# Router logits as extra columns of three products, and the merged stage written out in nine batches

### Which function is being tuned?

```python
deg = jnp.maximum(segment_sum(ones, dst, num_segments=6250), 1.0)
xn = _layernorm(x)                                           # 6250 nodes x 256
x = x + gnn(xn, ..., src, dst) + mix(xn)                     # 200000 edges; 8 heads
# gnn: c_s * (xn @ W_lm) + c_x * (segment sums / sqrt(deg)) @ W_lo
# mix: (q @ context * D_inv) @ Wproj + bproj
x = x + ffn(_layernorm(x))
# ffn: logits = xt @ Wr + br; the two best of 8 experts, weights from their softmax
#      each expert: layer norm, 256 -> 1024, gelu, 1024 -> 256
```

### What was edited?

`nodes` computes 16 more columns beside the values: the messages' part and the rows' own part of the logits; ScalarE copies them out, once a tile. `prepare` centres the router's weights and multiplies the message weights by them; at the end of `nodes` ten small products and five copies do the same for the output and projection weights. In `update` the product with the folded context has 288 columns for 256, the four node products 72 for 64 each, and the turning of the new rows, its copy and the router's product are gone; VectorE adds the four groups of eight columns of each tile. Four passes of VectorE over the extra columns of all tiles stand at the head of `update`. The steps of all engines are written out, without a loop. The batches are nine, of 4, 6, 7, 7, 7, 7, 5, 3 and 3 tiles, for eight, of 8, 8, 8, 8, 8, 3, 3 and 3; the product of ranks has two buffers, and the block table is computed after the last places. A tile's scatters are placed at most one tile to a step.

```diff
+LO = MUL + E
...
+            dve.wait_ge(columns, 1)
+            v.scalar_tensor_tensor(K.w_rc[:, :, :], p_router[:, 0:E].unsqueeze(1).to_broadcast([P, 2, E]), -1.0 / D,
+                                   K.w_r[:, :, :], ALU.mult, ALU.add).then_inc(centred, 1)
...
+            pe.wait_ge(router_in, 16)
+            for h in range(2):
+                x = nc.tensor.matmul(p_router[:, 0:E], K.ones[:, :], K.w_r[:, h, :], start=h == 0, stop=h == 1)
+            x.then_inc(columns, 1)
...
+                a.copy(K.z[:, bass.ds(n, 1), :].rearrange("p a z -> p (a z)"), ps_v[:, D:D + 2 * E])
...
+            act.wait_ge(onto, 1)
+            a.copy(K.w_lo[:, 1:4, MUL:], ps_T[:, E:4 * E].rearrange("p (g e) -> p g e", g=3))
+            a.copy(K.w_lo[0:MUL, 0, MUL:], ps_T[0:MUL, 0:E])
+            a.activation(K.w_lo[MUL:P, 0, MUL:], ps_T[MUL:P, 0:E], ACT.Identity, scale=1 / math.sqrt(3.0))
+            a.copy(K.w_pr[:, :, :], ps_T[:, 4 * E:6 * E].rearrange("p (h e) -> p h e", h=2))
+            a.copy(K.b_pr[:, :], ps_T[:, 6 * E:7 * E])
...
-                t.matmul(ps_v[:, 0:D], xa, K.w_kvT[:, 0, D:2 * D], start=True, stop=False)
-                t.matmul(ps_v[:, 0:D], xb, K.w_kvT[:, 1, D:2 * D], start=False, stop=True).then_inc(c["values"], 1)
+                t.matmul(ps_v[:, 0:D + 2 * E], xa, K.w_kvT[:, 0, D:], start=True, stop=False)
+                t.matmul(ps_v[:, 0:D + 2 * E], xb, K.w_kvT[:, 1, D:], start=False, stop=True).then_inc(c["values"], 1)
...
+            pe.wait_ge(c["xnT"], NT)
+            pe.wait_ge(onto_in, 16 * 3)
+            for g in range(4):
+                t.matmul(ps_T[:, g * E:(g + 1) * E], w_loT[:, g, :], K.w_rc[:, g // 2, :], start=True, stop=True)
+            for h in range(2):
+                for j in range(2):
+                    t.matmul(ps_T[:, (4 + h) * E:(5 + h) * E], w_proj[:, j, h * P:(h + 1) * P], K.w_rc[:, j, :],
+                             start=j == 0, stop=j == 1)
+            for j in range(2):
+                z = t.matmul(ps_T[:, 6 * E:7 * E], b_rows[:, j, :], K.w_rc[:, j, :], start=j == 0, stop=j == 1)
+            z.then_inc(onto, 1)
...
-SIZES = [8, 8, 8, 8, 8, 3, 3, 3]
-LOOPED = 4
-LOOP_END = 42
-ROUTING = 22
-LOOPED_TILES = sum(SIZES[:LOOPED + 1])
+SIZES = [4, 6, 7, 7, 7, 7, 5, 3, 3]
...
-        def in_steps(eng, end, body, turns=None, rolled=None):
-
-            known = lambda s: lambda behind: done_at.index(s - behind) if s - behind in done_at else None
-            for s in range(first_step, 10):
-                body(s, s % MOST, known(s))
-            with eng.Fori(0, (LOOP_END - 10) // MOST) as i:
-                if turns is not None:
-                    turns.append(i)
-                for j in range(MOST):
-                    body(i * MOST + (10 + j), (10 + j) % MOST,
-                         lambda behind, j=j: None if (2 + j - behind) % MOST else i + (2 + j - behind) // MOST)
-                if turns is not None:
-                    turns.clear()
-                    rolled()
-            for s in range(LOOP_END, end):
-                body(s, s % MOST, known(s))
...
+        scatters_at = {}
+        for n in range(NT):
+            b = batch_of[n]
+            s = max(done_at[b] + 4, max(scatters_at, default=0) + 1)
+            scatters_at.setdefault(s, []).append((b, n - FIRSTS[b]))
+
+        def batch_at(s, behind):
+            return done_at.index(s - behind) if s - behind in done_at else None
...
+                    z = i * SIZES[b] + j
+                    g.indirect_dma_start(out=K.slots_d, out_offset=bass.IndirectOffsetOnAxis(ap=where_i[b % 2][:, z:z + 1], axis=0),
+                                         in_=rows[:, i, FIRSTS[b] + j, :], in_offset=None, bounds_check=NROW - 1,
+                                         oob_is_err=True).then_inc(scattered[b % 2], 16)
+
+            for s in range(max(scatters_at) + 1):
+                b = batch_at(s, 0)
+                if b is not None:
+                    powers(b)
+                for b, j in scatters_at.get(s, []):
+                    scatter(b, j)
...
-                    t.matmul(ps_o[k][:, 0:D], share[k][:, h * P:(h + 1) * P], fold[:, h, :], start=h == 0, stop=False,
+                    t.matmul(grouped(ps_o[k]), share[k][:, h * P:(h + 1) * P], fold[:, h, :, :], start=h == 0, stop=False,
                              skip_group_check=True)
                 pe.wait_ge(c["midT"], n + 1)
                 for g in range(4):
-                    z = t.matmul(ps_o[k][:, g * MUL:(g + 1) * MUL], midT[k][:, g * P:(g + 1) * P],
-                                 (K.w_lo0 if g == 0 else K.w_lo1)[:, :], start=False, stop=True, skip_group_check=True)
+                    z = t.matmul(ps_o[k][:, g * LO:(g + 1) * LO], midT[k][:, g * P:(g + 1) * P], K.w_lo[:, g, :],
+                                 start=False, stop=True, skip_group_check=True)
                 z.then_inc(c["out"], 1)
-
-            def turn_x2(n, k):
-                pe.wait_ge(c["x2"], n + 1)
-                if n >= 2:
-                    pe.wait_ge(c["raw"], n - 1)
-                for h in range(2):
-                    z = t.transpose(ps_x[k][:, h * P:(h + 1) * P], K.x2[:, n, h * P:(h + 1) * P], K.ident[:, :])
-                z.then_inc(c["x2_turned"], 1)
-
-            def logits(n, k):
-                pe.wait_ge(c["xT"], n + 1)
-                for h in range(2):
-                    z = t.matmul(ps_x[k][:, D:D + E], xT[k][:, h * P:(h + 1) * P], w_rc[:, h, :],
-                                 start=h == 0, stop=h == 1)
-                z.then_inc(c["logits"], 1)
...
+                t.matmul(ps_o[1][:, h * D:(h + 1) * D], ctxT[:, h, :], K.w_projT[:, h, :], start=True, stop=True)
+            for h in range(2):
+                z = t.matmul(ps_l[:, h * E:(h + 1) * E], ctxT[:, h, :], K.w_pr[:, h, :], start=True, stop=True)
...
-                if 0 <= s - 1 < NT:
-                    turn_x2(s - 1, (s - 1) % 2)
...
-                if 0 <= s - 1 < NT:
-                    logits(s - 1, (s - 1) % 2)
...
-            def x2_turned(n, k):
-                act.wait_ge(c["x2_turned"], n + 1)
-                if past(n, 2):
-                    act.wait_ge(c["logits"], n - 1)
-                a.copy(xT[k][:, :], ps_x[k][:, 0:D]).then_inc(c["xT"], 1)
-
...
-                v.tensor_tensor(flat(K.x2[:, at(n), :]), ps_o[slot % 2][:, 0:D], resid[slot][:, :], ALU.add).then_inc(c["x2"], 1)
-
-            def raw_logits(n, k, j):
-                dve.wait_ge(c["logits"], n + 1)
-                v.tensor_copy(raw[:, j, :], ps_x[k][:, D:D + E]).then_inc(c["raw"], 1)
+                four = lambda a: a.rearrange("p (g n) -> p g n", g=4)
+                v.tensor_tensor(four(K.x2[:, n, :]), grouped(ps_o[slot % 2])[:, :, 0:MUL], four(resid[slot][:, :]),
+                                ALU.add).then_inc(c["x2"], 1)
+
+            def raw_logits(n, k):
+                v.tensor_reduce(K.z[:, n, E:], grouped(ps_o[k])[:, :, MUL:].rearrange("p g e -> p e g"), AX.X,
+                                ALU.add).then_inc(c["raw"], 1)
...
-                done(v.tensor_tensor(lg[:, 0:w, :], raw[:, slots, :], wide(power[:, 0, part]), ALU.mult))
+                done(v.tensor_tensor(lg[:, 0:w, :], K.z[:, at, 0:E], K.z[:, at, E:], ALU.add))
+                done(v.tensor_tensor(lg[:, 0:w, :], lg[:, 0:w, :], wide(power[:, 0, at]), ALU.mult))
...
+            over = lambda a: a[:, :].unsqueeze(2).to_broadcast([P, NT, E])
+            v.memset(fold[:, :, 1:, MUL:], 0.0)
+            done(v.tensor_tensor(K.z[:, :, 0:E], K.z[:, :, 0:E], over(K.sc_m), ALU.mult))
+            done(v.tensor_tensor(K.z[:, :, E:], K.z[:, :, E:], over(K.std), ALU.mult))
+            done(v.tensor_tensor(K.z[:, :, 0:E], K.z[:, :, 0:E], K.z[:, :, E:], ALU.add))
+            done(v.tensor_tensor(K.z[:, :, 0:E], K.z[:, :, 0:E], K.b_pr[:, :].unsqueeze(1).to_broadcast([P, NT, E]), ALU.add))
             dve.wait_ge(c["folded"], 1)
+            v.tensor_copy(fold[:, :, 0, MUL:], ps_l[:, 0:2 * E].rearrange("p (h e) -> p h e", h=2))
+            v.tensor_copy(fold[:, :, :, 0:MUL], ps_o[1][:, :].rearrange("p (h g n) -> p h g n", h=2, g=4)).then_inc(c["fold"], 1)
...
-            def body(s, j, batch):
-                if inside(s - 1):
-                    onto_residual(s - 1, (j - 1) % 4)
-                if inside(s - 2):
-                    raw_logits(s - 2, j % 2, s - 2 - LOOPED_TILES if past(s - 2, LOOPED_TILES) and static(s) else (j - 2) % MOST)
...
-                        if part == next_expert:
-                            counts_upto(b)
-                            if static(b) and b == NB_R - 1:
-                                blocks()
...
-            in_steps(dve, end_step, body, turns, rolled)
...
+            for s in range(first_step, end_step):
+                if 0 <= s - 1 < NT:
+                    onto_residual(s - 1, (s - 1) % 4)
+                    raw_logits(s - 1, (s - 1) % 2)
...
+                b = batch_at(s, 4)
+                if b is not None:
```

(116 more changed lines are left out.)

199 lines of the change are left out of this document (101 added, 98 removed).

### What does the profiler show before the change?

The page is one execution under the profiler, slowest core; times in us unless marked ns, Lnnn a source line. Parts: engine busy times, 40 slices in busy tenths (PEclk is TensorE's granted clock), DMA queues, the critical chain, the costliest instruction groups (busy, mean ns, idle before and its releaser), DMA issues. The chain is left out here.

```text
span 4181.7 us, 68419 instructions
## 1 busy us (share of the span) xinstructions
PE 3539.5 (85%) x16169; PEld 2965.8 (71%) x16169; DVE 2671.1 (64%) x4940; ACT 2638.9 (63%) x8253; POOL 2351.8 (56%) x2141
## 2 busy tenths in 40 slices
PE   6978888878888888889888888888878757999998
PEld 5867667666677676667676677676757756888887
DVE  7856766666676676667676666777784344656541
ACT  6666766666666676667676666766654435676752
POOL 6646666556566566556666665666542353544533
PEclk9989999999999999989999999999999878999999
DMA  7843333223233333223332332333223334545544
GB/s 235 281 140 92 85 86 87 82 80 87 81 87 87 84 88 89 80 78 88 87 88 83 86 87 83 87 82 88 76 63 103 88 91 125 141 126 146 126 115 133
DMA packets 321360, 431.06 MB, mean 103 GB/s; under 512 B 128875, under 2 KB 249143, under 8 KB 313079
## 3 DMA queue, kind: packets, MB, share of 16 engines
q0 software_dynamic: 105936, 253.72, 22.7%
q1 hardware_dynamic: 215335, 176.28, 14.1%
HBM read 365.18 MB, written 64.59 MB: 103 GB/s over the span
## 5 line engine op out<-in xcount | busy, mean ns | idle before, releaser
L812 POOL DMA_INDIRECT k_x<-gather_table,edges_edge x1612 | 1758.1, 1091 | 1097.7 <-issue 700.6
L831 ACT ACTIVATE k_x<-k_x,edges_edge 128x64 f32<-128x64 f32 x4836 | 1197.0, 334 | 33.6 <-DVE k_x L904 15.6
L959 PE MATMUL edges_ps_edge<-k_w_e,edges_hT 100*128 100x256 f32 x3224 | 861.1, 414 | 343.1 <-ACT edges_hT L823 179.8
L972 PE MATMUL edges_ps_sum<-k_x,edges_hot_y 128*128 128x256 f32 x3224 | 1005.7, 394 | 94.9 <-issue 58.9
L959 PEld LDWEIGHTS edges_ps_edge<-k_w_e,edges_hT 100*128 100x128 f32 x3224 | 652.2, 206 | 496.1 <-issue 284.8
L972 PE MATMUL edges_ps_sum<-k_x 128*128 128x256 f32 x3224 | 985.9, 387 | 13.7 <-issue 13.5
L841 ACT ACTIVATE edges_hot_y<-k_x,edges_edge 128x128 f32<-128x128 f32 x1612 | 516.3, 389 | 508.0 <-remote 345.5
L972 PEld LDWEIGHTS edges_ps_sum<-k_x,edges_hot_y 128*128 128x128 f32 x3224 | 627.4, 198 | 252.7 <-issue 130.4
L972 PEld LDWEIGHTS edges_ps_sum<-k_x 128*128 128x128 f32 x3224 | 630.2, 196 | 110.0 <-issue 18.0
L870 DVE TENSOR_TENSOR accumulators<-accumulators,edges_ps_sum 128x512 f32 x477 | 326.1, 684 | 424.3 <-remote 317.5
L904 DVE TENSOR_TENSOR k_x<-k_x,edges_ps_edge 128x512 f32<-128x512 f32 x403 | 275.7, 684 | 424.5 <-remote 351.3
(11 more groups left out here) (308 smaller groups left out, 4487.1 us busy)
## 6 DMA issues: line engine op xcount, KB each, us to landing
k_x<-in_w SPq DMA_DIRECT2D x64, 1024.0 KB
k_x<-gather_table,edges_edge POOLq DMA_INDIRECT x1612
el_parts<-nodes_el_parts SPq DMA_DIRECT2D x41, 384.0 KB
edges_el<-el_parts SPq DMA_DIRECT2D x355, 40.0 KB
edges_el<-el_parts SPq DMA_DIRECT2D x425, 20.0 KB
nodes_el<-in_el SPq DMA_DIRECT2D x41, 192.0 KB
k_x<-in_x SPq DMA_DIRECT2D x7, 896.0 KB
residual<-nodes_res SPq DMA_DIRECT2D x49, 128.0 KB
```

The source lines that it names most:

```text
L812: nc.gpsimd.indirect_dma_start(out=rows[k][:, j, :], out_offset=None, in_=K.table_d.rearrange("t p d -> (t p) d"), in_offset=bass.Indirect ...
L831: x = nc.scalar.activation(g[:, j, D + MUL * (i + 1):D + MUL * (i + 2)], g[:, j, 2 * D:MSG], ACT.Identity, scale=y[k][:, j, 1 + i:2 + i])
L959: x = t.matmul(ps_e[k % 2][:, j * 256:(j + 1) * 256], hT[k % 2][:, j * P:(j + 1) * P], K.w_e2[:, :], start=True, stop=True)
L972: x = t.matmul(into[:, :, o, :], rows_hot[:, j, :], msg[k % 2][:, j, o * D:(o + 1) * D], start=j % ph.len == 0 and o == 0, stop=(j + 1) % ...
```

### What were the times without the change?

| | |
|---|---|
| time, median of 3 runs | 4162.6 us (4129.53 to 4211.89) |
| the profiled execution | 4183.44 us, its span 4181.7 us |
| TensorE, VectorE, ScalarE, GpSimd busy | 85%, 64%, 63%, 56% of the span |
| granted TensorE clock, mean | 0.93 |
| DMA | 431.06 MB, mean 103 GB/s |

### Faster or slower?

Change in run time: -1.6%.

The changed kernel took 4091.5 us (median of 4 runs, 4077.82 to 4106.9), against 4164.05 us for the kernel before on the same chip. The ratio is 0.9836, with a 95% interval of 0.9803 to 0.9869: between 54 and 82 us less, inside 2%. The profiled execution took 4077.82 us, its span 4076.1 us.

What follows compares the result with a forecast made beforehand. TensorE was taken to bound the merged stage while uninterrupted, then GpSimd's scatters. 78 us gained in the steps, less 15 us lost at the end and 10 us of added work, gave 53 us less: 4110 us, range 4060 to 4155.

Steps and rivals of the forecast that it cites:

- the likeliest case: Whole kernel: time within 2% of the kernel before, chance 0.74.
- The pace of a step: Merged stage, uninterrupted: TensorE sheds some 0.65 us of router work a tile, gains 0.13 us, leaving 3.2 us a tile.
- The cause of the idle time: Looped steps of the merged stage: TensorE's 11.5 us idle per pass was put down to fetching the loop's instructions.
- The steps' gain: Merged stage: 32 looped tiles fall from 192 to about 122 us, the other 17 save 8 us; up to 78 us.
- GpSimd at the end: End of the merged stage: GpSimd's last scatters follow the last step, so 15 us of the gain is lost.
- Work added elsewhere: Node stage: 16 more columns cost 4 us; small products and passes at the stages' ends about 6 us.

### Why the forecast held in its total, and where its steps failed

The forecast was 4110 us, 53 us less; measured were 4091.5 us against 4164, by the interval 54 to 82 us less, within the range of 4060 to 4155 and, as the likeliest case had it, within 2%. Its account of the stops was wrong, and three of its terms were off, two of them in opposite directions by the same 15 us, so that the total came out close partly by luck. A stop is here a gap of over 0.8 us in which neither VectorE nor ScalarE has an instruction; "the steps" are the 48 from the first to the last of the 49 residual sums, read from one traced execution of each kernel.

**Main cause.** The router's logits no longer take products and transposes of their own on TensorE: they ride as columns in products that run anyway. With only the loop written out the kernel took as long as before (ratio 1.0002, 0.9976 to 1.0028). With the columns as well, in the old eight batches, it took 0.9859 (0.9827 to 0.9890). With the old products put back into the changed kernel it took 0.9952 (0.9936 to 0.9969), where the whole change, on another chip, has 0.9836 (0.9803 to 0.9869). So the columns are worth some 48 to 59 us, each figure good to some 15 us. In the traces they shorten the steps by 40.6 us beside the nine batches (238.4 to 197.8) and by 30.8 us beside the old eight (247.1 to 216.3). In the merged stage the 48 steps went from 260.6 to 197.8 us. That 62.8 us splits by three kernels that leave out the 98 indirect scatters, in which no stop is left:

- 23.8 us: the columns in undisturbed steps (180.6 us with the products put back, 156.8 us with the columns).
- 6.8 us: loop and batches in undisturbed steps (187.4 against 180.6 us).
- 32.2 us: less time lost to the scatters. With them the stage before took 73.2 us longer than without (260.6 - 187.4), the stage after 41.0 us (197.8 - 156.8), and the changed kernel with the products put back 57.8 us (238.4 - 180.6). About half of the reduction, 16.8 us, comes with the columns; why they lose less to the scatters isn't shown.

**The pace of a step: right.** TensorE, full while nothing interrupts it, was to lose 0.65 us of router's work a tile and gain 0.13 us of columns, and so an uninterrupted step was to fall from 3.7 to 3.2 us. It went from 3.70 to 3.15 us, with TensorE still full (13.00 of 13 us).

**The cause of the idle time: wrong.** In the kernel before, VectorE, ScalarE and SyncE ran the steps as a loop, and the forecast took VectorE's waits at the jump and in mid-pass, up to 5.10 us, for fetching of the loop's instructions, since the inputs seemed to be there. Three measurements say otherwise, and the second names the scatters, the small indirect writes that GpSimd issues. Writing the loop out left 53.2 of 62.3 us of stops. Leaving the scatters out removed all of them, with the loop in place. And the transfers of before in the looped stretch from 3222 to 3395 us show only 8 packets on the queues for instructions, fewer than the same steps have written out. The transfer view (queue, kind: packets, MB, share of 16 engines) gives the loop first, the written-out kernel from 3152 to 3317 us second:

```profile
q0 software_dynamic: 1728, 0.06, 0.8%
q8 instruction: 8, 0.13, 0.3%
```

```profile
q0 software_dynamic: 1728, 0.06, 0.9%
q8 instruction: 8, 0.13, 0.4%
q14 instruction: 7, 0.06, 0.3%
```

Fetches that the scatters hold up would be a rival that both kernels without scatters leave standing. The longest stop of the changed kernel (3247.4 to 3252.2 us) speaks against it: no packet on these queues falls into it, and the next one starts 2.1 us after it has ended. It is the same in the stop of before that ends with the 5.10 us wait: none from 3212.6 to 3216.4 us, the next 1.4 us later.

Without scatters the step at the jump took some 5.8 us for 3.7, but 4.6 us of it stand in the written-out code too, where VectorE works on a batch's best expert in that step. So the jump costs some 1.2 us, 4 us in the stage. The Trainium skill, page "Runtime: NRT & Kernel Launch", section "Instruction fetch mechanics", says that a taken branch whose target isn't in the current window of two pages has to fetch that page first. No such fetch shows at these jumps: queue 14 carried 7 packets for these steps written out and none in the loop, and queue 8 carried 8 in both.

What misled was the column of releasers. The stopped instructions read what TensorE writes, but the name beside them in the trace was a transfer of the first stage, or "remote". And the product that VectorE waited for is recorded as done early: in the kernel after it ends at 3197.90 us (3197.21 + 0.69), and the line that waits for it begins at 3201.47 us. Ends of products are modelled in this profile, so the records can't say whether TensorE or its signal was late. How a scatter does this stays open.

**The steps' gain: too large.** The looped tiles were put at 3.8 us, 0.6 us above the bare pace for batch work and bursts of transfers, so 78 us saved in all; 62.8 us were. The stops stayed, 36.7 us of them, and with them half clock for 37.5 us. The median step of the kernel after is 3.72 us, but steps of 5 to 8 us lie among them.

**GpSimd at the end: a cost that didn't come.** 15 us were counted as lost because GpSimd's scatters would follow the last step. They already did: the last scatter came 32.3 us behind the last residual sum in the kernel before, and 30.7 us behind it in the changed one. From the last sum to the experts' first product it was 61.6 and 62.3 us. The overhang was in the old time already, and it didn't grow; only what is added to it would have counted. GpSimd does hold up the experts in both: without scatters the same stretch took 43.5 and 44.0 us.

**Work added elsewhere: half of the estimate.** 4 us were put on the node stage and 6 us on the small products and passes at the stages' ends. The node stage's last context product came 4.8 us later (262.3 to 267.1 us), 1.1 us of which arose ahead of the stage, so that 3.7 of the 4 us came; the edges' first product came 4.9 us later (272.9 to 277.8). So the small products and passes at the end of the nodes cost next to nothing, and the start of the merged stage even got 2.9 us shorter (15.2 to 12.3 us from the last edge sum to the first residual sum).

The two misses of 15 us, in the steps and at the end, cancel by luck. The measured sum is -62.8 (steps) + 4.9 (work ahead of the edges) - 2.9 (start of the stage) + 0.7 (its end) - 4.4 (experts, 703.5 to 699.1 us) = -64.5 us, beside the 68 us (54 to 82) of the timed runs; the edge stage, whose time varies by itself from run to run, is left out.

### What carries over to other kernels?

Before idle time is put down to a cause, look at what the stopped instruction reads rather than at the releaser's name, and take the suspected cause away alone: one kernel without the scatters and one without the loop separated here what the trace had mixed. Where one engine sets the pace, small products folded as columns into products that run anyway are worth what they leave free on it (0.55 us a step here), and a chain with fewer handovers also lost less to interruptions here (41.0 against 57.8 us in one execution each, why is open). A helper engine's sum of busy time is a limit only if its last work would end later than it does now.

### What did the runs show of the hardware?

The 98 scatters move next to nothing, but the 48 steps took 41 to 73 us longer with them. The transfer view of the kernel after, over the merged stage, gives the packets and then the queues:

```profile
DMA packets 27673, 23.91 MB, mean 121 GB/s; under 512 B 4632, under 2 KB 27652, under 8 KB 27652
...
q1 hardware_dynamic: 25284, 23.58, 56.1%
q0 software_dynamic: 2368, 0.08, 0.9%
```

GpSimd's queue takes 0.9% of the 16 engines' time, and still VectorE and ScalarE, where they wait for TensorE, stand still in the bursts or just behind them. The Trainium skill, page "DMA: Bandwidth & Descriptors", section "Specifications", says that below 512 B the transfer engine reads, modifies and writes. The scatters' packets are that small (0.08 MB in 2368 of them); whether this has a part in the stops, no run here shows. Packets of that size alone don't make a stop: the kernel before without its scatters moved 2220 under 512 B in its steps and had none.

A longer stop costs twice: behind it TensorE runs at half clock for a while. In the kernel after, the same product took 1.14 us ahead of a stop and 2.13 us behind it; 68.7 us of the stage before were at half clock, and none where the scatters were left out of the kernel after.
